# Cross attention in a six-layer decoder: the mask of 9 of 20 score tiles is written into PSUM by ScalarE instead of added by a second matmul

## The edit

For the odd tiles from 3 to 19 (`WRITTEN`), ScalarE copies the mask in `bias_T` (bf16) into the tile's PSUM bank (f32), right behind the exponential that read the bank last and after waiting for that exponential to end. TensorE then adds the score product to what stands in the bank (`start=False`), in one matmul instead of two. The other eleven tiles are as before.

```diff
@@ -844,11 +844,14 @@
         bias_in = [sem(f"x_bias_in{i}") for i in range(4)]
         part_in = [sem(f"x_part_in{kt}") for kt in range(KTX)]
         top_split, top_ps, top_sb, top_in = sem("x_top_split"), sem("x_top_ps"), sem("x_top_sb"), sem("x_top_in")
-        top_reset, split_s = sem("x_top_reset"), sem("x_split")
+        top_reset, split_s, bias_set = sem("x_top_reset"), sem("x_split"), sem("x_bias_set")
         x_ps, exp_done, pv_done = sem("x_x_ps"), sem("x_exp_done"), sem("x_pv_done")
         o_copied, o_ps, o_norm = sem("x_o_copied"), sem("x_o_ps"), sem("x_o_norm")
         oT_ps, oT_sb, y_ps, y_done = sem("x_oT_ps"), sem("x_oT_sb"), sem("x_y_ps"), sem("x_y_done")
         block = ctx.enter_context(nc.Block())
+
+
+        WRITTEN = range(3, NT_X, 2)
 
 
         EXP0, PV0, M0, ONE = 3, KTX, NM + 1, 1
@@ -1079,6 +1082,14 @@
                             act.wait_ge(pv_done, used)
                         act.wait_ge(x_ps, there)
                         nc.scalar.activation(probs[:, n % 8, :], bank[:, 1 + n % 3, :], ACT.Exp).then_inc(exp_done, 1)
+                        if n + 3 in WRITTEN:
+                            kt, b = (n + 3) // 4, (n + 3) % 2
+                            loaded_part, read = s * 48 + 48, s * NT_X + (EXP0 + n + 1)
+                            for value in (loaded_part, read):
+                                act.compute_val(value)
+                            act.wait_ge(part_in[kt], loaded_part)
+                            act.wait_ge(exp_done, read)
+                            nc.scalar.copy(bank[:, 1 + n % 3, :], bias_T[:, kt, b * 512:(b + 1) * 512]).then_inc(bias_set, 1)
                 if g + 1 < G:
                     rows_of_maxima(g + 1)
                 if g >= 2:
@@ -1363,13 +1374,20 @@
                         for c in range(4):
                             n, j, b = 4 * kt + c, c // 2, c % 2
                             used = s * NT_X + (EXP0 - 2 + n if n >= 3 else EXP0 - 1 + min(n, 1))
-                            pe.compute_val(used)
-                            pe.wait_ge(exp_done, used)
                             out = bank[:, 1 + n % 3, :]
-                            nc.tensor.matmul(out, keys_x[:AUG, kt, j, :], q_aug[:AUG, GH * g + j, b * 512:(b + 1) * 512],
-                                             start=True, stop=False)
-                            nc.tensor.matmul(out, net.ident_b[:], bias_T[:, kt, b * 512:(b + 1) * 512],
-                                             start=False, stop=True).then_inc(x_ps, 1)
+                            if n in WRITTEN:
+                                there = s * len(WRITTEN) + (WRITTEN.index(n) + 1)
+                                pe.compute_val(there)
+                                pe.wait_ge(bias_set, there)
+                                nc.tensor.matmul(out, keys_x[:AUG, kt, j, :], q_aug[:AUG, GH * g + j, b * 512:(b + 1) * 512],
+                                                 start=False, stop=True, skip_group_check=True).then_inc(x_ps, 1)
+                            else:
+                                pe.compute_val(used)
+                                pe.wait_ge(exp_done, used)
+                                nc.tensor.matmul(out, keys_x[:AUG, kt, j, :], q_aug[:AUG, GH * g + j, b * 512:(b + 1) * 512],
+                                                 start=True, stop=False)
+                                nc.tensor.matmul(out, net.ident_b[:], bias_T[:, kt, b * 512:(b + 1) * 512],
+                                                 start=False, stop=True).then_inc(x_ps, 1)
                             if g < G - 1 and n < NM:
                                 if n == 0:
                                     there, taken = s * 16 + 16, s + 1
```

## The computation

```python
q = _split_heads(Q @ W_Q.T)
k = _split_heads(K @ W_K.T)
v = _split_heads(V @ W_V.T)
scores = jnp.einsum('bhqd,bhkd->bhqk', q, k) / jnp.sqrt(jnp.float32(DK))
scores = jnp.where(mask == 0, -jnp.inf, scores)
weights = jax.nn.softmax(scores, axis=-1)
weights = jnp.nan_to_num(weights, nan=0.0)
attn = jnp.einsum('bhqk,bhkd->bhqd', weights, v)
attn = attn.transpose(0, 2, 1, 3).reshape(Q.shape[0], Q.shape[1], D)
return attn @ W_O.T
```

## Where the time went without the edit

| | |
|---|---|
| median of 3 runs | 1159.53 us (1151.45 to 1160.27) |
| the profiled execution's own time | 1155.91 us |
| its span in the trace | 1154.1 us |
| TensorE busy | 916.9 us |
| VectorE busy | 668.0 us |
| ScalarE busy | 546.8 us |
| maxima (line 1120), VectorE | 256 x 887 ns |
| exponentials (line 1081), ScalarE | 320 x 600 ns |
| score products (line 1369), TensorE | 320 x 385 ns |
| mask products (line 1371), TensorE | 320 x 384 ns |
| loop of the change | about 342 to 665 us of the span, granted TensorE clock 0.96 to 1.00 |

### Its profile

How to read it: one execution, slowest core, us unless ns; L and a number is a source line. 1 busy time by engine, 2 the same in 40 slices (tenths; PEclk the granted TensorE clock), 3 DMA queues, 4 the chain that set the end, 5 groups by cost and what they waited for, 6 DMA issues and landing times. The chain is left out here.

```text
span 1154.1 us, 20022 instructions
## 1 busy us (share of the span) xinstructions
PE 916.9 (79%) x6229; PEld 501.7 (43%) x6229; DVE 668.0 (58%) x1771; ACT 546.8 (47%) x929; POOL 181.6 (16%) x105
## 2 busy tenths in 40 slices
PE   5578999946669999999999953777699999996622
PEld 2453444334443233323322241364367777776402
DVE  7667886136657767677676055533454444443487
ACT  3666566724566555555555742513244444442131
POOL 9869883040000000000000010000000000000000
PEclk9868999966789999999999986887799999998755
DMA  3766554035765555555554200000000000000000
GB/s 111 174 154 196 172 158 144 2 112 186 258 203 156 145 162 148 154 151 155 155 144 111 79 20 0 10 10 26 0 1 1 1 1 0 0 0 1 0 30 18
DMA packets 90866, 102.33 MB, mean 89 GB/s; under 512 B 35624, under 2 KB 60140, under 8 KB 90284
## 3 DMA queue, kind: packets, MB, share of 16 engines
q1 hardware_dynamic: 89992, 101.26, 30.7%
q10 hardware_dynamic: 804, 0.20, 0.1%
HBM read 90.27 MB, written 10.96 MB: 88 GB/s over the span
## 5 line engine op out<-in xcount | busy, mean ns | idle before, releaser
L1120 DVE CUSTOM_DVE_ANT_0 bank<-bank,x_bias,x_top 128x640 f32<-128x640 f32 x256 | 211.9, 887 | 63.9 <-PE bank L1267 63.4
L1081 ACT ACTIVATE x_work<-bank 128x512 f32<-128x512 f32 x320 | 182.5, 600 | 121.1 <-PE bank L1371 113.2
L723 POOL TENSOR_SCALAR r_zero<-r_raw 128x1024 bf16<-128x1024 int32 (+1 forms) x56 | 140.0, 2515 | 19.3 <-DMA r_raw<-in_mask_Bx1xSxS_ik 13.2
L1369 PE MATMUL bank<-x_q_aug,x_keys_x 96*128 96x512 bf16 x320 | 123.3, 385 | 7.9 <-DMA x_q_aug<-x_top_rows 7.5
L1371 PE MATMUL bank<-x_bias_T,ident_b 128*128 128x512 bf16 x320 | 122.8, 384 | 0.0
L408 ACT ACTIVATE a_work<-bank 128x512 f32<-128x512 f32 (+3 forms) x192 | 85.2, 495 | 48.9 <-PE bank L650 38.0
L1265 PE MATMUL bank<-x_keys_m,x_q_aug 96*128 x256 | 102.0, 400 | 6.5 <-DVE x_top L1120 3.0
L2069 PE MATMUL bank<-Z,d_pT 128*128 128x128 f32 x816 | 100.1, 277 | 0.0
L2045 PE MATMUL bank<-ZT,d_yq 128*128 128x512 f32 (+1 forms) x208 | 94.9, 592 | 2.4 <-DVE d_top L1932 1.3
L2069 PEld LDWEIGHTS bank<-Z,d_pT 128*128 128x128 f32 x816 | 96.1, 194 | 0.0
L1965 DVE CUSTOM_DVE_ANT_0 d_scores<-bank,d_zero 128x1024 f32<-128x1024 f32 (+1 forms) x49 | 54.4, 1111 | 66.5 <-PE bank L2045 66.5
(11 more groups left out here) (368 smaller groups left out, 1403.2 us busy)
## 6 DMA issues: line engine op xcount, KB each, us to landing
r_raw<-in_mask_Bx1xSxS_ik SPq DMA_DIRECT2D x48, 512.0 KB, 3.7
x_bias_T<-scr_bias SPq DMA_DIRECT2D x80, 256.0 KB, 2.6
x_bias<-scr_mask SPq DMA_DIRECT2D x56, 320.0 KB, 3.3
x_raw<-in_mask_Bx1xSxS_ik SPq DMA_DIRECT2D x3, 2560.0 KB, 10.1
x_keys_x<-scr_k SPq DMA_DIRECT2D x80, 48.0 KB, 1.8
scr_k<-x_k_kept SPq DMA_DIRECT2D x14, 240.0 KB, 2.3
x_keys_m<-scr_k SPq DMA_DIRECT2D x14, 240.0 KB, 2.7
Z<-in_ctx SPq DMA_DIRECT2D x5, 640.0 KB
```

What stands on the lines that cost most here:

```text
L723: nc.gpsimd.tensor_scalar(self.zero[:, slot, 0:b - a], self.raw[:, n % 3, 0:b - a], 0.0, None, ALU.is_equal).then_inc(self.marked, 1)
L1081: nc.scalar.activation(probs[:, n % 8, :], bank[:, 1 + n % 3, :], ACT.Exp).then_inc(exp_done, 1)
L1120: nc.vector.tensor_tensor_reduce(out=m_bank(n), in0=m_bank(n), in1=bias[:, qt, :], scale=1.0, scalar=top[:, at:at + 1], op0=ALU.add, op1=A ...
L1369: nc.tensor.matmul(out, keys_x[:AUG, kt, j, :], q_aug[:AUG, GH * g + j, b * 512:(b + 1) * 512], start=True, stop=False)
```

## Expected

The prediction took a circle through VectorE to bound the passes with maxima, and ScalarE to become the limit in the last group. Its sum was 1159.5 + 9 + 6 = about 1174 us, range 1163 to 1184.

## Timing with the edit

New time over old: 1.0117, so slower.

| | before | after |
|---|---|---|
| median | 1159.72 us (4 runs, 1151.45 to 1160.27) | 1172.35 us (4 runs, 1170.00 to 1172.83) |
| ratio, 95% interval | | 1.0117 (1.0076 to 1.0159) |
| span of the profiled execution | 1154.1 us | 1168.0 us |
| first score product to last copy of the sums | 341.77 to 664.92: 323.15 us | 339.95 to 678.61: 338.66 us |
| of it, the 14 passes with maxima | 294.26 us | 300.31 us |

The stretch of the change grew by 15.5 us. The rest of the program took 1.6 us less, and the span grew by 13.9 us.

The account below looks back on a forecast made before the run.

Parts of the forecast that it names:

- The saved matmuls of odd tiles bring nothing where maxima run: 14 passes with maxima: odd tiles lie off the circle through VectorE, so the 31 us saved gain about zero.
- ScalarE can hold the copies between maxima: Passes with maxima: ScalarE, idle 121 us in all, has room for the copies there.
- The copy for tile 19 costs 0.65 us in each of 14 passes, 9 us: Last four tiles of passes with maxima: the copy stands exposed between back-to-back exponentials, about 0.65 us a pass, 9 us.
- The last group becomes ScalarE's, 3 us a pass, 6 us in all: Last two passes: nine copies ask 5.9 us of a pass, ScalarE becomes the limit, 6 us for both.
- the sum: A last-group pass: 20 x 0.49 + 5.9 + 1.7 of turnaround = 17.4 us against 14.4.
- The strongest way to the other side: 14 passes: products with the values start 0.2 us earlier, 4 times each, 11 us, 1149 us; faster by over 1%: 0.07.

## Review

### Why the prediction was right

The forecast was 1174 us, from 9 us for the ends of the passes and 6 us for the last group; measured were 1172.35 us against 1159.72.

A pass is 20 score tiles. The first 14 passes have maxima for VectorE between their first 16 tiles; the last two, the last group, have none. The circle is the chain that sets the pace between maxima: VectorE frees a bank, then TensorE computes a maximum's product, the products with the values, one score tile and the next maximum's product, and VectorE starts again. The stretch is the time from the first score product to the last copy of the sums, read from one profiled execution of each kernel.

The main cause of the slowdown is ScalarE's copies where its exponentials are already the path: in the last four tiles of every pass and in the whole last group. With only 46 of the 144 copies taken out, those for tiles 17 and 19 of the 14 passes and those of the last group, the kernel took 1155.76 us, against 1157.61 for the kernel before beside it. The matmuls that the change saves are not on the path: with them left out and no copies at all the kernel took 1154.09 us, and with the copies but no saving 1170.90.

- **The saved matmuls of odd tiles bring nothing where maxima run: right.** Two matmuls of 0.21 us spacing stand on the circle from VectorE to VectorE, and both belong to the even tile behind the products with the values. The circle took 2.39 us before and after. On an odd tile the 0.21 us turned into a longer wait of TensorE for VectorE. The counter-test moved the copies to the even tiles 4, 8, 12 and 16 of the 14 passes: VectorE's wait fell from 0.83 to 0.61 us and the kernel from 1157.61 to 1152.99 us. One detail was wrong: the prediction put tiles 4, 8, 12 and 16 in this place. The products of a part of four tiles come only after the next part's tiles, so tile 4 has none before it, and no maximum follows tile 16. Only tiles 8 and 12 lie on the circle. Tile 16 lies on the way to the last four exponentials, where its matmul counted too (3.90 to 3.68 us from tile 16 to the next pass).
- **ScalarE can hold the copies between maxima: right.** 98 copies there, 57.8 us of ScalarE, left the stretch at 323.58 us (323.15 before).
- **The copy for tile 19 costs 0.65 us in each of 14 passes, 9 us: mechanism right, the term too large.** From the first of the last four exponentials to the load for the last products it was 2.12 us and became 2.82, and TensorE's way from tile 16 to the next pass grew by 0.60 us. The 14 passes together grew by 6.1 us, not 9. The seven inside a group (the first of its two) grew by 3.7 us: six of them by about 0.6 us each, the very first by nothing, but TensorE ran it at a granted clock of 0.87 before and 0.90 after (the 0.96 to 1.00 noted for the loop does not hold for this pass). The seven that end one grew by only 2.4 us: before, TensorE waited behind five of them, up to 0.91 us each and 3.0 us in all, for the DMA of the rows of maxima, and after the change behind none. The delay was partly spent in time that was lost before.
- **The last group becomes ScalarE's, 3 us a pass, 6 us in all: mechanism right, the term too small.** It cost 9.5 us. From its first exponential to the first of the next, a pass took 19.1 us, where the sum had 17.4. A copy and two exponentials take 1.69 us (1.63 in the sum), which makes 0.5 us over nine copies. Most of the rest was missing from the sum: ScalarE no longer works without a break. In each pass it stood idle 0.97 or 1.00 us before tile 8. There TensorE, after waits of 0.56 us for copies, was granted 1.2 GHz, and its products with the values took 1.90 or 1.78 us instead of 1.05. With both matmuls kept beside the copies, TensorE stayed at 2.4 GHz after the same waits, ScalarE had no such break, and the two passes were 1.2 us shorter, with more work. That run still shows 37.2 us against 28.9, so the copies are the larger part, 8.3 us, and the clock about 1 us.
- The two errors, 3 us too many and 3.5 us too few, cancelled, and that was luck: the sum had 15 us and the stretch grew by 15.5 us (the median of the whole kernel by 12.6). The time was closer than its terms.
- **The strongest way to the other side (odd tiles let the products with the values start earlier, 11 us) did not occur.** With the saving alone and no copies, the products with the values still came behind the maximum's product, which waits for VectorE. What it gained was 1.3 us in the last group and 1.9 us in the 14 passes, 1.1 of them in the first pass at a higher granted clock.

The Trainium skill, "TensorE: Matmul & The Clock Gate", section "HAM oscillation", says that gaps in TensorE's work bring its clock back down in the middle of a kernel. The trace shows such a fall, 0.50 granted at 646 to 648 us. But the section's example waits for DMA, and here the waits were for copies, 0.56 us each. The kernel with the same waits and both matmuls on odd tiles stayed at 1.00, so in these two profiled executions the waits alone did not bring the clock down.

The Trainium skill, "ScalarE: Activation LUTs", section "Table sets: the hidden batching unit", says that cheap functions such as copy are in every table set. The trace agrees: 144 copies between exponentials, and two table loads in the stretch before and after.

### What to carry to other kernels

Before moving work off a busy engine, find which of its instructions stands behind the last wait of the circle: here equal matmuls were worth 0.21 us on one tile and nothing on its neighbour. An idle share of ScalarE is an average as well, so look for the stretches in which it has no gap (a run of exponentials that the next step waits for) and keep added work out of them. Moving work away can also thin TensorE's stream enough that its clock falls, and then what remains takes longer: here it made the last group 1.2 us slower than with the extra matmuls.

### What was not expected of the hardware

- With fewer matmuls the last group was slower: 38.35 us with one matmul on odd tiles, 37.19 us with two, the clock at 0.50 in one stretch of each pass in the first and at 1.00 in the second.
- A copy from SBUF to PSUM (bf16 to f32, 512 columns) took 589 ns, one from PSUM to SBUF (f32) 585 ns. The Trainium skill, "ScalarE: Activation LUTs", section "Step-by-step: what each stage is for", calls PSUM the faster destination for ScalarE; these rows, with different sources and types, show no advantage.
- A copy that waits for the exponential just before it starts 0.68 us after that exponential (571.71 to 572.39), while exponentials that follow each other start 0.49 us apart; what follows a copy without waiting for it starts 0.52 us later (572.39 to 572.91).
